# Perceiver kernel: two value tiles moved directly behind a round's first weighing, two score units moved to the second and third step

**Profile.** The page is one execution under the profiler, slowest core; times in us unless marked ns, Lnnn a source line. Parts: engine busy times, 40 slices in busy tenths (PEclk is TensorE's granted clock), DMA queues, the critical chain, the costliest instruction groups (busy, mean ns, idle before and its releaser), DMA issues.

```text
span 911.8 us, 21931 instructions
## 1 busy us (share of the span) xinstructions
PE 854.5 (94%) x7662; PEld 661.0 (72%) x7662; DVE 631.6 (69%) x1112; ACT 427.1 (47%) x578; POOL 185.5 (20%) x221
## 2 busy tenths in 40 slices
PE   1889999999999999999999999998999999999798
PEld 1567777777777777777777778654688888788676
DVE  5677577577676676686685764699487878787483
ACT  2226666666666666667666652300233333233122
POOL 4081120120220220220220001350033232322000
PEclk9859999999999999999999999999899999999898
DMA  5675446457456356367547133210000000000000
GB/s 168 152 187 123 137 115 167 129 119 167 122 126 167 115 133 167 107 141 174 187 106 168 49 141 110 81 39 0 7 17 16 14 19 19 13 17 10 1 1 7
DMA packets 43866, 85.16 MB, mean 93 GB/s; under 512 B 11615, under 2 KB 26656, under 8 KB 41888
## 3 DMA queue, kind: packets, MB, share of 16 engines
q1 hardware_dynamic: 43822, 84.62, 35.7%
HBM read 45.03 MB, written 0.25 MB: 50 GB/s over the span
## 4 chain that ended last, share of the span: by engine, by line
PE 73%; DVE 11%; issue 11%; ACT 2%; SPq 1%; DMA 1%; DVEq 0%; POOL 0%; ACTq 0%; POOLq 0%
PE ps L1446 10%; PE ps L1633 9%; PE ps L1458 9%; PE ps L1364 8%; PE ps L1354 7%; PE ps L1347 7%; DVE cu L906 6%; PE ps L1641 6%; PE ps L1654 5%; PE ps L1634 2%; PE ps L1373 1%; PE ps L1380 1%; PE ps L1607 1%; PE ps L1309 1%; PE ps L1609 1%
## 5 line engine op out<-in xcount | busy, mean ns | idle before, releaser
L906 DVE TENSOR_REDUCE cu<-ps 128x1 f32<-128x448 f32 x448 | 250.5, 618 | 53.1 <-PE ps L1364 51.2
L656 ACT ACTIVATE pr<-ps 128x1024 f32<-128x1024 f32 x196 | 190.1, 1023 | 66.5 <-PE ps L1446 65.5
L435 POOL TENSOR_TENSOR pause<-pause 128x1 f32<-128x1 f32 x41 | 13.4, 327 | 574.4 <-DVE mr L918 382.0
L1364 PE MATMUL ps<-khl,qp 32*128 32x448 f32 x448 | 123.8, 480 | 2.6 <-DVE khl L896 0.5
L1446 PE MATMUL ps<-qs,ks 128*128 128x256 f32 x784 | 122.6, 296 | 3.3 <-ACT qs L615 3.1
L1446 PEld LDWEIGHTS ps<-qs,ks 128*128 128x128 f32 x784 | 101.9, 190 | 21.6 <-issue 20.5
L1458 PE MATMUL ps<-pr,v 128*17 128x128 f32 x3136 | 104.7, 274 | 0.5 <-DVE ps L983 0.5
L1633 PE MATMUL ps<-ks,ct 128*128 128x512 f32 x352 | 98.2, 400 | 0.3 <-ACT pr L776 0.3
L1458 PEld LDWEIGHTS ps<-pr,v 128*17 128x17 f32 x3136 | 77.2, 97 | 22.2 <-issue 19.2
L1364 PEld LDWEIGHTS ps<-khl,qp 32*128 32x128 f32 x448 | 57.6, 186 | 48.7 <-DVE cu L906 14.1
L896 DVE SCALAR_TENSOR_TENSOR khl<-ps,bk,khl 128x448 fp32r<-128x448 f32 x56 | 37.3, 684 | 77.2 <-ACT khl L603 77.2
(11 more groups left out here) (262 smaller groups left out, 1107.3 us busy)
## 6 DMA issues: line engine op xcount, KB each, us to landing
ks<-khl SPq DMA_DIRECT2D x168, 224.0 KB, 5.0
nm<-maxima SPq DMA_DIRECT2D x14, 1024.0 KB, 4.6
raw<-in_ctxT SPq DMA_DIRECT2D x14, 448.0 KB, 3.7
raw<-in_ctxT SPq DMA_DIRECT2D x28, 224.0 KB, 4.3
ffw<-in_mask_q SPq DMA_DIRECT2D x1, 1568.0 KB, 9.3
raw<-in_ctxT SPq DMA_DIRECT2D x12, 128.0 KB, 2.2
raw<-in_ctxT SPq DMA_DIRECT2D x22, 64.0 KB, 1.8
raw<-in_ctxT SPq DMA_DIRECT2D x44, 32.0 KB, 2.0
```

Source lines behind the costliest of these rows:

```text
L656: nc.scalar.activation(pr[:, (HALVES * b + u) % 4, :], bank(2 * (u % 2), 2), ACT.Exp).then_inc(S["e0_exp"], 1)
L906: V.tensor_reduce(cu2[:, h, half:half + 1], ps[:, use_bank(n), 0:NB], AX_X, ALU.max).then_inc(S["e0_red"], 1)
L1364: mm(ps[:, use_bank(n), 0:NB], qp[part, t, e, :], khl[part, 0, t, half * NB:(half + 1) * NB], start=True, stop=True).then_inc(S["e0_head"], 1)
```

**Timings so far.**

| | before |
|---|---|
| median of 3 runs (lowest to highest) | 909.96 us (904.78 to 910.73) |
| the profiled execution: own time / span | 913.62 us / 911.8 us |
| TensorE matmul busy | 854.5 us (94%) |
| TensorE weight load busy | 661.0 us (72%) |
| VectorE busy | 631.6 us (69%) |
| ScalarE busy | 427.1 us (47%) |
| GpSimd busy | 185.5 us (20%) |
| chain that ended last | TensorE 73%, VectorE 11%, issue 11% |
| line 906, reduction of a unit (VectorE) | 448 times, 618 ns each |
| line 1364, a unit's scores (TensorE) | 448 times, 480 ns each |
| line 1354, value tiles (TensorE) | 490 matmuls, 299 ns each |

**Task.**

```python
q = (query @ Wq + bq).reshape(B, Nq, H, D).transpose(0, 2, 1, 3)
k = (key_value @ Wk + bk).reshape(B, Nkv, H, D).transpose(0, 2, 1, 3)
v = (key_value @ Wv + bv).reshape(B, Nkv, H, D).transpose(0, 2, 1, 3)
attn = jnp.clip(jnp.einsum('bhqd,bhkd->bhqk', q, k) * scale, -CLAMP, CLAMP)
attn = jax.nn.softmax(attn, axis=-1)
x = jnp.einsum('bhqk,bhkd->bqhd', attn, v).reshape(B, Nq, Cq) @ Wo + bo
```

**Modification.** The first step's list has the value tiles `V0`, `V1` directly behind `W` and five units instead of seven; the second and the third step have six units instead of five. All items, their number and their sizes stay.

```diff
-LIST = [["K0", "F", "K1", "S", "K2", "K3", "W", "m", "m", "m", "V0", "V1", "m", "m", "V2", "V3", "m", "m"]]
-LIST += [["S", "m", "m", "m", "W", "m", "m"]] * 5
+LIST = [["K0", "F", "K1", "S", "K2", "K3", "W", "V0", "V1", "m", "m", "m", "V2", "V3", "m", "m"]]
+LIST += [["S", "m", "m", "m", "W", "m", "m", "m"]] * 2
+LIST += [["S", "m", "m", "m", "W", "m", "m"]] * 3
 LIST += [["W", "R0", "R1", "V4", "V5", "V6", "R2", "R3", "L", "", "", "S"]]
```

**Forecast.** TensorE was taken to bound the kernel where the change acts. The first step's 0.9 us saved less 0.5 us in the next two gives 0.4 us a round, about 5 us over 13 rounds: 905 us, between 899 and 911.

**Outcome.** The edit cost 0.61% of the run time.

| | before | after |
|---|---|---|
| median of 9 runs (lowest to highest) | 909.27 us (903.83 to 912.56) | 915.08 us (911.52 to 915.76) |
| ratio after / before, 95% interval | | 1.0061 (1.0033 to 1.0089) |
| the profiled execution: own time / span | 913.62 / 911.8 us | 913.0 / 911.2 us |
| one round, first row of maxima to the next, mean of 12 | 34.53 us | 35.01 us |
| first step from its weighing on, in the round shown | 6.03 us | 5.42 us |

The kernel became 0.6% slower, where 905 us was forecast. The two profiled spans do not show it: in the profiled execution of before the start took longer, and the second round's first row of maxima came at 95.76 us, against 90.26 us after. From there the next twelve rounds last 414.31 us before and 420.09 us after: 5.8 us more, as much as the medians differ.

The account below looks back on a forecast made before the run.

Parts of the forecast that it names:

- The value tiles take away a wait of the first step: First step: V0 and V1 behind the weighing fill two waits for VectorE, 0.54 and 0.55 us a round, leaving 0.3 us.
- The first step shrinks by 0.9 us, 0.4 of it only moved: First step from its weighing on: 6.03 us falls to 5.1 us; two units, 0.4 us, only move to later steps.
- Six reductions make steps two and three 0.25 us longer each: Second and third step: 3.3 us of VectorE's work beside some 3.45 us of TensorE's; each grows by about 0.25 us.
- TensorE bounds the second step, as it is busy for all of 3.24 us: Second step: TensorE is busy for all of 3.24 us, VectorE has 2.76 us of work, so TensorE bounds it.
- The strongest way to the other side: Second and third step take 3.7 us, the first keeps a 0.6 us wait: some 0.3 us lost a round, 914 us.

**Why the prediction was wrong.**

The change was forecast to save 5 us (905 us, 899 to 911); it cost 5.8 us in the medians, 915.08 against 909.27 us, ratio 1.0061 (1.0033 to 1.0089). The main cause: the sixth unit (one block of scores on TensorE, which VectorE then reduces to its maxima) of the second and of the third step has to wait until VectorE has reduced the third unit of that step, as only three PSUM banks go round. So each of the two steps grew by a whole reduction, 3.24 to 3.77 us and 3.26 to 3.78 us, 1.05 us a round, while the first step gave back only 0.61 us (6.03 to 5.42 us). Over twelve rounds the mean went from 34.53 to 35.01 us, twelve times 0.48 = 5.8 us.

Point by point:

- *The value tiles take away a wait of the first step.* This failed. The prediction had the three units and the value tile behind them wait for VectorE twice, for its second read of the key blocks and for its reduction of the first unit, 0.54 and 0.55 us a round, and left 0.3 us of that. The two ran side by side. From the first unit's start to its free bank it takes 1.26 us, a unit's scores (0.47 us) and a reduction (0.62 us) and two short gaps, and the value tile three places on needs just that bank. With the value tiles moved, the units no longer waited for the key blocks, and the three units still held TensorE for 1.26 us, now in front of the next value tiles; the third of them waited 0.35 us for the copy of a value tile, where it had waited 0.33 us for a key block. With the two units moved but these value tiles left in their old place the round took 35.01 us, the same as in the changed kernel (915.12 us): moving the value tiles was worth nothing. Moved alone, with all seven units left in the first step, they made the round longer, 35.12 against 34.53 us, as then four units stood in a row behind the second pair of value tiles. The second of the two figures was misread besides: the 7.2 us (0.55 us a round) that the units' line spent on reductions lie in the round's fifth step. The value tile's own wait stands at another line and is 0.56 us in one round; that the two agree is luck.
- *The first step shrinks by 0.9 us, 0.4 of it only moved.* Mis-sized: 0.61 us. The term that was off is that of the three units and the wait behind them, 0.6 + 0.3 us in the sum and 1.26 us in the trace; the weighing, the value tiles and the last two units came as forecast. With the units moved alone the first step took 5.51 us, so 0.52 us came from the two units that left; the 0.09 us that the value tiles added were lost again in the second step, 3.77 against 3.69 us.
- *Six reductions make steps two and three 0.25 us longer each.* This step cost the most: it was 0.53 and 0.52 us. The prediction put the work of each engine side by side, 3.3 us of VectorE's and 3.45 us of TensorE's, and took as a model a later step of 3.48 us with 3.31 us of VectorE's work (it is the round's fifth step, not the fourth, as it was called). But that step has five units on TensorE. VectorE is fuller there because a reduction is left over from the step before, where three small operations of VectorE, some 0.17 us each, came in between; no sixth unit waits in it. What counts is the loop across both engines: three reductions, the sixth unit, the scores, the next step's first unit up to its reduction, 1.69 + 0.44 + 1.14 + 0.50 = 3.77 us.
- *TensorE bounds the second step, as it is busy for all of 3.24 us.* Misread. With reductions of half the width and the same TensorE work that step took 2.94 us: some 0.3 us of the full bar was waiting, between matmuls whose modelled times overlap the waits. The Trainium skill, "Trainium Kernel Development and Optimization", Performance Expectations, says that "matmul busy time (the `TensorMatrix` row) is a bad metric for how close a kernel is to roofline, because matmuls are pipelined." These traces agree: busy for 3.24 of 3.24 us before, 2.94 of 2.94 us with shorter reductions.
- *The strongest way to the other side* came near the mechanism, steps of 3.7 us for six reductions with three banks and a gap at each step's head, and its time, 914 us, is 1 us off. It took the wait behind the first value tiles for 0.6 us, 5.4 us for the first step, which came to 5.42 us. The prediction gave it no chance of its own, as 914 us lies within 1% of before (0.74), and left it out of the range, which ended at 911 us.

That the reduction's length decides, and not TensorE's own work for a sixth unit, is shown: with reductions of half the width in both orders the second step went from 2.94 to 3.08 us, 0.14 us for the unit instead of 0.53 us, the third, which with the order before waited for ScalarE, stayed at 3.18 us, and the first fell from 5.72 to 5.21 us. The changed order then was the faster one, 32.32 against 32.69 us a round (876.96 against 882.96 us). The Trainium skill, "Perfetto Trace Analysis", Optimization Strategy, says of gaps that repeat on the engine that should be saturated that they can mean too little SBUF or PSUM for the next tile to be allocated (it names the buffer count). The trace agrees for PSUM: the sixth unit's wait, 0.35 us ahead of its weights in one round's second step, comes twice in every round, 9 us in 13 rounds, and the reduction of the unit three places before ends it. A fourth bank was not tried.

**What to carry to other kernels.**

Where two engines hand buffers to each other, write down the loop, not each engine's load: with b buffers, item k waits for item k - b to be read out, and one more item between two fixed pieces of work can cost a whole read-out (0.53 us here) even though neither engine is full. Before counting a wait as saved, look for a second one that ends at the same moment, as the two stood side by side here for 1.26 us. And a busy bar without gaps on a pipelined engine is no proof that it sets the pace; compare the starts of the same group in two places.

**What the runs showed of the hardware.**

With the value tiles alone moved and all seven units left in the first step, TensorE's granted clock fell in some rounds. The columns are length, PE, PEld, DVE, ACT and POOL busy, granted clock, DMA share and GB/s; the first step, the second, and a later round without it:

```profile
171.13:177.94 6.81, 6.24 (x60) 4.23 (x59) 4.27 (x8) 3.54 (x8) 0.00 (x0) 0.96 0.68 154
177.94:183.13 5.19, 5.19 (x46) 3.53 (x46) 2.62 (x5) 2.30 (x3) 0.00 (x0) 0.50 1.03 211
197.85:233.08 35.23, 34.36 (x386) 26.39 (x382) 23.58 (x49) 23.35 (x33) 6.20 (x4) 1.00 0.54 134
```

Behind a first step in which TensorE was busy for 6.24 of 6.81 us, and towards whose end the clock had begun to fall (0.96), it was 0.50, the lower of its two levels (1.2 GHz), for the whole second step, which took 5.19 us instead of 3.25 us, and the round took 37.71 us against 35.1 to 35.2 us in nine others. Three of twelve rounds did so, about 7.9 us in all (3 x 2.6). Other rounds of the same execution passed through the same order at 1.00; why it hit these three is open. Over the twelve rounds of each of the other five kernels the granted clock was 1.00.
